# Weights of an attention stage prepared during the stage before it, and that stage's slots reordered

**Profiler page.** One profiled execution on the slowest core, in us unless ns is written; L12 is line 12 of the kernel. 1 busy time (PEld: TensorE's weight loads), 2 busy tenths in 40 slices (PEclk: granted clock), 3 DMA queues, 4 the chain that ended last, 5 costly groups with the idle time before them and its releaser, 6 DMA issues. The chain is left out here.

```text
span 3155.7 us, 64953 instructions
## 1 busy us (share of the span) xinstructions
PE 2861.1 (91%) x21844; PEld 2014.9 (64%) x21844; DVE 2248.7 (71%) x6582; ACT 1816.5 (58%) x4171; POOL 1891.9 (60%) x1807
## 2 busy tenths in 40 slices
PE   7889989989989999999999999687699989968979
PEld 6747757757757657657657667565366666655666
DVE  4567777767767777777777777465788888865656
ACT  6646646546656556556556556343576777756543
POOL 2358768768767767767767767400555656628710
PEclk8999999999999999999999999899799999989979
DMA  4017627627537537537547446401445444445420
GB/s 145 28 33 140 115 47 136 108 57 133 103 63 136 98 64 132 96 73 129 90 84 122 85 74 118 91 28 58 94 82 78 85 80 89 79 119 176 154 66 28
DMA packets 794054, 293.14 MB, mean 93 GB/s; under 512 B 720880, under 2 KB 768504, under 8 KB 793468
## 3 DMA queue, kind: packets, MB, share of 16 engines
q1 hardware_dynamic: 793726, 288.98, 45.5%
HBM read 100.13 MB, written 12.58 MB: 36 GB/s over the span
## 5 line engine op out<-in xcount | busy, mean ns | idle before, releaser
L1042 PE MATMUL ps<-cross_pT_sb,cross_v_sb 128*128 128x256 f16 (+1 forms) x4992 | 701.0, 273 | 4.7 <-DVE cross_pT_sb L1257 4.7
L1144 ACT ACTIVATE cross_sc_sb<-cross_sc_sb,cross_nmx_sb 128x1024 f32<-128x1024 f32 (+1 forms) x512 | 493.7, 964 | 201.5 <-DVE cross_nmx_sb L1282 199.2
L892 POOL TENSOR_TENSOR cross_stage_sb<-cross_sc_sb,cross_stage_sb 128x1024 f16<-128x1024 f32 x256 | 545.9, 2132 | 20.7
L1042 PEld LDWEIGHTS ps<-cross_pT_sb,cross_v_sb 128*128 128x128 f16 (+1 forms) x4992 | 471.7, 98 | 120.1 <-DVE cross_pT_sb L1257 6.0
L1277 DVE CUSTOM_DVE_ANT_0 cross_sc_sb<-ps,cross_mask_sb,cross_nm_sb 128x512 f32<-128x512 f32 (+1 forms) x768 | 452.0, 589 | 58.4 <-PE ps L1004 56.7
L890 POOL CAST cross_stage_sb<-cross_sc_sb 128x1024 f16<-128x1024 f32 x256 | 265.6, 1037 | 342.2 <-ACT cross_sc_sb L1144 340.7
L1257 DVE TENSOR_TENSOR cross_pT_sb<-ps,cross_pT_sb 128x512 f16<-128x512 f32 (+1 forms) x512 | 249.0, 486 | 159.5 <-ACT cross_pT_sb L1127 159.5
L1004 PE MATMUL ps<-cross_kT_lo_sb,cross_qT_hi_sb 128*128 128x512 f16 (+1 forms) x1024 | 342.1, 334 | 0.0
L1004 PE MATMUL ps<-cross_kT_hi_sb,cross_qT_hi_sb 128*128 128x512 f16 (+1 forms) x1024 | 340.2, 334 | 0.8 <-DVE cross_nm_sb L1277 0.8
L1004 PE MATMUL ps<-cross_kT_hi_sb,cross_qT_lo_sb 128*128 128x512 f16 (+1 forms) x1024 | 340.8, 333 | 0.0
L2460 ACT ACTIVATE rotary_sc_sb<-rotary_sc_sb,rotary_nm_sb 128x128 f32<-128x128 f32 (+1 forms) x512 | 228.0, 447 | 99.5 <-DVE rotary_nm_sb L2539 99.4
(11 more groups left out here) (417 smaller groups left out, 7380.6 us busy)
## 6 DMA issues: line engine op xcount, KB each, us to landing
cross_bq_sb<-x_bq SPq DMA_DIRECT2D x64, 256.0 KB, 3.8
memory_c_in_sb<-ctxT SPq DMA_DIRECT2D x8, 1601.0 KB, 8.0
cross_c_in_sb<-ctxT SPq DMA_DIRECT2D x24, 512.0 KB, 5.8
memory_v_in_sb<-ctx SPq DMA_DIRECT2D x8, 1536.0 KB
cross_mask_sb<-mask SPq DMA_DIRECT2D x45, 256.0 KB, 3.1
cross_pT_sb<-cross_stage_sb SPq DMA_TRANSPOSE x512, 3.2
cross_wq_in_sb<-x_wq SPq DMA_DIRECT2D x4, 512.0 KB, 8.8
cross_wo_in_sb<-x_wo SPq DMA_DIRECT2D x4, 512.0 KB, 10.3
```

Source lines behind the costliest of these rows:

```text
L892: pool.tensor_tensor(lo, p, hi, ALU.subtract).then_inc(split_lo, 1)
L1042: last = pe.matmul(ps[:, OB[m % 2], 0:2 * P], v[vv][0:rows[e], e, g * HD:(g + 1) * HD], pT(m % 2, pp, e)[0:rows[e]].rearrange("p g s -> p ...
L1144: act.activation(piece, piece, ACT.Exp, bias=nmx[:, n % 3:n % 3 + 1], scale=-1.0, accum_out=sums[:, n, part:part + 1]).then_inc(exp_done i ...
```

**Old kernel.**

- median of 3 runs: 3155.97 us (3153.39 to 3156.39)
- the profiled execution: time, span: 3157.56 us, 3155.7 us
- TensorE (PE) busy: 2861.1 us, 91% of the span
- VectorE (DVE) busy: 2248.7 us, 71%
- GpSimd (POOL) busy: 1891.9 us, 60%
- ScalarE (ACT) busy: 1816.5 us, 58%
- experts: last operation of the stage before, last store: 2029.77 us, 2195.93 us
- rotary: first load, last store: 2199.16 us, 2819.3 us

**Reference program.**

```python
q, k, v = x @ Wq.T + bq, x @ Wk.T + bk, x @ Wv.T + bv      # [B, S, heads, 64]
q, k = apply_rope(q), apply_rope(k)
scores = jnp.einsum('bkgsd,bktd->bkgst', qg, k) * SCALE
scores = scores * key_weights.reshape(1, NUM_KV, GROUP, 1, 1)
a = jax.nn.softmax(jnp.where(causal, scores, -jnp.inf), axis=-1)
o = jnp.einsum('bkgst,bktd->bkgsd', a, v)
x = _layernorm(x + o.reshape(B, S, 2048) @ Wo.T + bo)
```

**Patch.**

- Ahead of the experts a new object allocates rotary's split weights, biases and tables and the buffers that they are loaded into. The experts stage issues their loads after its own; ACT makes the high parts, GpSimd multiplies the query weights by the key weights and makes the low parts, one piece (eleven in all) to an iteration. After the experts' first rows are stored they are loaded into a buffer `x0`, which rotary uses for sequence 0.
- Rotary's own loads, scalings and splits are gone.
- Rotary's slots: tiles start two slots earlier, scores are made three slots ahead instead of two, high parts, low parts and transposes of query and key tiles come one slot later, and the order within a slot changes on VectorE (maxima and outputs ahead of the rotation), GpSimd and the DMA queue.
- The norm of rotary's rows: GpSimd makes a factor and a shift, ACT applies them (VectorE did).

```diff
 def experts_stage(...):                       # SyncE
             load(1)
             load(2)
+            early.loads(sp)
             for i in range(B):
...
                 s.store_x(sp, i)
+                if i == 2:
+                    sp.wait_ge(s.xo_stored, 16 * 2)
+                    early.load_x0(sp, s.x_out)
+            early.all_loaded(sp)
...
-            for i in range(B):                # GpSimd
-                s.norm_pool(pool, i)
+            early.second_row(pool)
+            for n in range(NH + 2):
+                if n >= 3 and n % 2 == 1:
+                    s.norm_pool(pool, (n - 3) // 2)
+                if 0 <= n - 2 < len(early.order):
+                    early.weigh(pool, n - 2)
+                if 0 <= n - 3 < len(early.order):
+                    early.lo(pool, n - 3)
...
                     silu(n + 1, 0)            # ACT
                     silu(n + 1, 1)
+                if 0 <= n - 3 < len(early.order):
+                    early.hi(act, n - 3)
...
+class RotaryEarly:
+        self.order = [("k", 0), ("v", 0), ("q", 0), ("q", 1), ("q", 2), ("q", 3), ("o", 0), ("o", 1), ("o", 2), ("o", 3), ("b", 0)]
...
+    def weigh(self, pool, n):
+        if what[0] == "q":
...
+            for dc in range(DC):
+                z = w[:, dc, y].rearrange("p (n e) -> p n e", e=HD)
+                last = pool.tensor_tensor(z, z, kw, ALU.mult)
+            last.then_inc(self.weighed, 1)
...
+    def hi(self, act, n):
...
+        act.activation(t_[0][:, x, y], w[:, x, y], ACT.Copy, scale=W)
+        act.activation(w[:, x, y], w[:, x, y], ACT.Copy, scale=W).then_inc(self.hi_made, 1)
...
+    def lo(self, pool, n):
...
+        pool.tensor_tensor(t_[1][:, x, y], w[:, x, y], t_[0][:, x, y], ALU.subtract).then_inc(self.lo_made, 1)
...
 def rotary_stage(...):
-    slot_of = [NH * t // NT - 23 for t in range(NT)]
+    slot_of = [NH * t // NT - 25 for t in range(NT)]
...
-                if tile_at(m - 4, "k"):       # SyncE; "q" alike
+                if m >= 8 and m % G == 0 and (m - 8) // G < B * GROUPS:
+                    turn_outputs((m - 8) // G)
+                if tile_at(m - 5, "k"):
...
+            def factors(i):                   # GpSimd
+                pool.wait_ge(s.var_ready, i + 1)
...
+                pool.tensor_tensor(s.rstd[:], s.ve[:], k.neg_half[:, 0:ST], ALU.pow).then_inc(s.rstd_ready, 1)
+                pool.wait_ge(s.rstd_ready, i + 1)
+                pool.tensor_tensor(shift[:], nmean[:], s.rstd[:], ALU.mult).then_inc(shift_ready, 1)
...
             for m in range(FIRST, LAST):
+                if m >= 7 and (m - 7) % G == 0 and (m - 7) // G < B * GROUPS:
+                    split_outputs((m - 7) // G)
+                if tile_at(m - 4, "qk"):
+                    low_part(*tile_at(m - 4, "qk"))
                 if tile_at(m - 1, "qk"):
                     sum_parts(*tile_at(m - 1, "qk"))
-                if tile_at(m - 3, "qk"):
-                    low_part(*tile_at(m - 3, "qk"))
...
-                if 0 <= m + 2 < HEADS:        # TensorE
-                    scores(m + 2)
+                if 0 <= m + 3 < HEADS:
+                    scores(m + 3)
...
-                if tile_at(m - 2, "qk"):      # ACT
-                    high_part(*tile_at(m - 2, "qk"))
-                if m in (1, 3, 5, 7):
-                    output_weights_hi(m // 2)
+                if tile_at(m - 3, "qk"):
+                    high_part(*tile_at(m - 3, "qk"))
+                if sequence_at(m, NH + RES_LAG + 3) is not None:
+                    normalised(sequence_at(m, NH + RES_LAG + 3))
...
                 if 0 <= m - 1 < HEADS:        # VectorE
                     probs_lo(m - 1)
-                if tile_at(m - 1, "qk"):
-                    rotate(*tile_at(m - 1, "qk"))
                 if 0 <= m + 2 < HEADS:
                     maxima(m + 2)
                 if m >= 6 and (m - 6) % G == 0 and (m - 6) // G < B * GROUPS:
                     outputs((m - 6) // G)
+                if tile_at(m - 1, "qk"):
+                    rotate(*tile_at(m - 1, "qk"))
...
-                if m in (2, 4, 6, 8):
-                    output_weights_lo(m // 2 - 1)
```

More of the change, by code:

```diff
@@ L1722, in experts_stage @@
     s.close()
+    early.staging.close()
 def memory_stage(k, x_in, x_out, ctxT_in, ctx_in, mask_in):
@@ L2095, in memory_stage, with __init__, sb, sem @@
     s.close()
-def rotary_stage(k, x_in, x_out, wq, bq, wk, bk, wv, bv, wo, bo, key_w, cos_in, sin_in):
+class RotaryEarly:
+    WSCALE, NH, NKV, HD = 64.0, 32, 8, 64
+    def __init__(self, k, wq, bq, wk, bk, wv, bv, wo, bo, key_w, cos_in, sin_in):
+        self.k, self.ctx, self.staging, self.sems = k, ExitStack(), ExitStack(), []
+        NH, NKV, HD = self.NH, self.NKV, self.HD
+        OW, KVW, OT = NH * HD, NKV * HD, NH * HD // P
+        self.a = dict(wq=wq, bq=bq, wk=wk, bk=bk, wv=wv, bv=bv, wo=wo, bo=bo, kw=key_w, cos=cos_in, sin=sin_in)
+        self.x0 = self.sb("x0", [P, ST, D])
+        self.wq_p, self.wk_p, self.wv_p, self.wo_p = ([self.sb(f"{name}_{part}", [P, c, n], F16) for part in ("hi", "lo")]
+                                                      for name, c, n in (("wq", DC, OW), ("wk", DC, KVW), ("wv", DC, KVW),
+                                                                         ("wo", OT, D)))
+        self.bias = self.sb("bias", [2, 2 * KVW + OW], F16)
+        self.bo = self.sb("bo", [P, D])
+        self.cos, self.sin, self.nsin = (self.sb(n, [P, ST, HD // 2]) for n in ("cos", "sin", "nsin"))
+        self.bias_hi = self.sb("bias_hi", [2, 2 * KVW + OW], F16, at=self.staging)
+        self.b_in = self.sb("b_in", [2, 2 * KVW + OW], at=self.staging)
+        self.second, self.kw = self.sb("second", [2, 1], at=self.staging), self.sb("kw", [P, NH], at=self.staging)
+        self.wq_in, self.wk_in, self.wv_in, self.wo_in = (self.sb(f"{name}_in", [P, c, n], at=self.staging) for name, c, n in (
+            ("wq", DC, OW), ("wk", DC, KVW), ("wv", DC, KVW), ("wo", OT, D)))
+        self.order = [("k", 0), ("v", 0), ("q", 0), ("q", 1), ("q", 2), ("q", 3), ("o", 0), ("o", 1), ("o", 2), ("o", 3), ("b", 0)]
+        self.loaded = {what: self.sem(f"loaded_{what[0]}{what[1]}") for what in self.order}
+        self.hi_made, self.lo_made, self.weighed, self.second_made, self.kw_loaded, self.x0_loaded, self.bo_loaded = (
+            self.sem(n) for n in ("hi_made", "lo_made", "weighed", "second_made", "kw_loaded", "x0_loaded", "bo_loaded"))
+        whole = slice(None)
+        self.pieces = {("k", 0): (self.wk_p, whole, whole, self.wk_in), ("v", 0): (self.wv_p, whole, whole, self.wv_in)}
+        for a in range(4):
+            self.pieces["q", a] = (self.wq_p, whole, slice(a * KVW, (a + 1) * KVW), self.wq_in)
+            self.pieces["o", a] = (self.wo_p, slice(4 * a, 4 * a + 4), whole, self.wo_in)
+    def sb(self, name, shape, dt=F32, at=None):
+        return (at or self.ctx).enter_context(self.k.nc.sbuf_tensor(f"rotary_{name}_sb", shape, dt, side="right"))
+    def sem(self, name):
+        self.sems.append(self.k.nc.alloc_semaphore(name=f"rotary_early_{name}"))
+        return self.sems[-1]
+    def loads(self, sp):
+        a, KVW = self.a, self.NKV * self.HD
+        rows = {w: a["w" + w].rearrange("(c p) n -> p c n", p=P) for w in "kvqo"}
+        sp.dma_start(self.kw[:], a["kw"].partition_broadcast(P)).then_inc(self.kw_loaded, 16)
+        for what in self.order:
+            if what[0] != "b":
+                _, x, y, w = self.pieces[what]
+                sp.dma_start(w[:, x, y], rows[what[0]][:, x, y]).then_inc(self.loaded[what], 16)
+        loaded = self.loaded["b", 0]
+        sp.dma_start(self.b_in[:, 0:KVW], a["bk"].partition_broadcast(2)).then_inc(loaded, 16)
+        sp.dma_start(self.b_in[:, KVW:2 * KVW], a["bv"].partition_broadcast(2)).then_inc(loaded, 16)
+        sp.dma_start(self.b_in[:, 2 * KVW:], a["bq"].partition_broadcast(2)).then_inc(loaded, 16)
+        sp.dma_start(self.cos[:], a["cos"].rearrange("(s p) e -> p s e", p=P)).then_inc(loaded, 16)
+        sp.dma_start(self.sin[:], a["sin"].rearrange("(s p) e -> p s e", p=P)).then_inc(loaded, 16)
+        sp.dma_start(self.bo[:], a["bo"].partition_broadcast(P)).then_inc(self.bo_loaded, 16)
+    def load_x0(self, sp, x_out):
+        sp.dma_start(self.x0[:], one(x_out, 0)).then_inc(self.x0_loaded, 16)
+    def all_loaded(self, sp):
+        sp.wait_ge(self.x0_loaded, 16)
+        sp.wait_ge(self.bo_loaded, 16)
+    def second_row(self, pool):
+        pool.tensor_scalar(self.second[:], self.k.ident[0:2, 1:2], -self.WSCALE, None, ALU.mult).then_inc(self.second_made, 1)
+    def weigh(self, pool, n):
+        what = self.order[n]
+        HD, NKV = self.HD, self.NKV
+        if what[0] == "q":
+            _, x, y, w = self.pieces[what]
+            if what[1] == 0:
+                pool.wait_ge(self.kw_loaded, 16)
+            pool.wait_ge(self.loaded[what], 16)
+            kw = self.kw[:, NKV * what[1]:NKV * (what[1] + 1)].unsqueeze(2).to_broadcast([P, NKV, HD])
```

(155 more changed lines are left out.)

33 lines of the change are left out of this document (4 added, 29 removed).

**Predicted.** The prediction took rotary's head to be bound by waiting and its steady part to have little left to win with TensorE busy 90.3 of 100 us; -22 - 3 - 9 + 3 + 1 = -30 us gave 3126 us, range 3104 to 3142.

**Effect.** Faster: a run takes 1.5% less time than it did.

The changed kernel takes 3105.96 us (3105.16 to 3110.48, 4 runs) against 3156.15 us before: 50 us less, a ratio of 0.9845 with a 95% interval of 0.9833 to 0.9857. The profiled spans are 3155.7 and 3104.2 us, 51.5 us apart. Marks that both traces have show where the difference arose: the stores of the experts' first and last rows, rotary's first exponential, the stores of rotary's first and last rows, and the first store of the stage after.

| stretch | before | after | difference |
|---|---|---|---|
| span's start to the experts' first store | 2106.4 | 2106.5 | +0.1 |
| to the experts' last store | 89.5 | 97.2 | +7.7 |
| to rotary's first exponential | 57.2 | 31.9 | -25.3 |
| to rotary's first store | 111.5 | 102.4 | -9.1 |
| to rotary's last store (7 sequences) | 454.7 | 430.0 | -24.7 |

A forecast was written before the change was run, and what follows sets the result against it.

The forecast's parts named there:

- The head, 20 to 23 us sooner: Head of rotary: with weights split during the experts, key product near 2204, first exponential near 2230 instead of 2253.07.
- The output weights' split among the first heads, 3 us: Rotary's first heads: the output weights' split no longer stands among them, another 3 us gained.
- The steady part, about 9 us: Rotary's steady part: earlier maxima shorten ACT's 87.3 us wait, norm leaves VectorE; 1 to 1.5 us a sequence.
- The norm "takes 13.9 us off VectorE": Rotary's steady part: moving the norm to ACT, which has room, frees 13.9 us of VectorE, within the 9 us.
- The experts, 3 us: Experts stage: moved splits fit beside TensorE's work but sit ahead of turned copies in ACT's order; 3 us charged.
- GpSimd's extra factor at the end, +1 us: End of rotary: GpSimd's extra factor for the norm costs under 1 us.
- The way to the slower side: Steady part waits 4 us a sequence, splits slow experts by 8 us: about 3170 us; chance of slower 0.03.

The follow-up runs named there:

- outputs' path: Changed kernel with only GpSimd's split of the outputs and the queue's transposes of them behind the tiles' again: 3123.13 us, ratio to before 0.9897.

**Why the prediction was right on the way and short on the size.**

The main cause of the 50 us: two gains of like size. The head of the rotary stage no longer waits for weights, which took 25.3 us off the stretch from the experts' last store to the first exponential; and the new slot orders with the norm on ACT took 33.8 us off the rest of the stage, 9.1 in the first sequence and 24.7 in the seven that follow. The experts gave 7.7 back. With all slot orders put back, and the preparation and the norm on ACT kept, the kernel took 3143.2 us, 37 above the changed one (3106.0) and 13 below the one before, so without the orders the change would have been worth a quarter of what it is.

The prediction said 3126 us (3104 to 3142), by a sum of -22, -3, -9, +3 and +1. The measured time lies 2 us inside the lower end: the head was sized well, the steady part and the experts were not.

- *The head, 20 to 23 us sooner.* Right. The key product was put 5 us after the stage's first load and came 3.9 after it; the first exponential was put at 31 and came at 28.5, from 53.9. With all slot orders put back the first exponential still came 33.3 us after the experts' last store (31.9 in the changed kernel, 57.2 before), so the preparation makes nearly all of this gain and the orders little.
- *The output weights' split among the first heads, 3 us.* Perhaps half: with all slot orders put back, the stretch from the first exponential to the first store still fell from 111.5 to 110.1 us, though that kernel also has the norm on ACT, and no run parts the two. The other 7.7 of its 9.1 us belong to the orders.
- *The steady part, about 9 us, because TensorE was busy 90.3 of 100 us.* This step failed, by its size. The wait it named, ACT's for the maxima, did shrink (72.0 to 30.4 us of 390), but the seven sequences gained 24.7 us. TensorE stood 34.7 us of 390 before, which was taken for a remainder; more than half of that were two waits behind other work in an engine's order, which the trace of before had already: 11.9 us for transposed outputs and 10.4 for low parts of probabilities. After the change they are gone and 1.2 us, while the wait for exponentials grew from 11.9 to 19.7. The busy share, 91.1% before and 94.2% after, hides part of the gain: the matmuls of those 390 us would take 368.4 at the later rate, 21.6 less, of which 13.5 are idle time and 8.1 are busy time. The granted clock, at 0.50 for 6.8 us before and never after, accounts by my estimate for 3.4 of the 8.1 (half of 6.8); the rest is not explained.
- *The norm "takes 13.9 us off VectorE", counted within those 9 us.* Mis-sized: with the norm alone back on VectorE the kernel took 3125.1 us, 19 more. There one of its two operations lasted as long as a GpSimd operation beside it (2.32 us in place of 0.41), with the work that TensorE needs next behind it, and TensorE stood 3.37 us each time, 16.9 of 390, with 17.1 us at half its clock. The idle share of VectorE, 15 of 100 us, did not absorb it.
- *The experts, 3 us.* Mis-sized: 7.7 us. The pieces on ACT do fit beside its work, but each delays the turned copy behind it, and the first five stores drew 17.24 us apart where they had been 16.42, 3.3 us in all. The split of the biases, on two partitions, held ACT for 5.6 us and GpSimd for 6.0; the store after it came 17.4 us behind the fifth instead of 12.9, and TensorE waited 4.5 us in the last two iterations. That is read from the trace; no run took the biases away alone.
- *GpSimd's extra factor at the end, +1 us.* About right, 0.6 us: the last sequence took 4.2 us from its residual sum to its store, where it took 3.6 with the norm back on VectorE.
- *The way to the slower side, a slot order that makes the steady part wait.* It did not come, but it exists, one line away. With the scores alone put back to a lead of two slots the kernel took 3159.0 us, as slow as before; with the rotation alone put back ahead of the maxima, 3142.6.

The parts of the new order are not a sum of gains. Put back one at a time they cost 53 us (scores), 37 (rotation), 17 (outputs' path) and, beside them, 19 (norm); all orders together cost 37. Maxima ahead of the rotation pay only when the scores are there already, else VectorE waits for them with the rotation behind (68.8 us in 390). Scores a slot sooner pay only when the maxima free the two banks soon, else TensorE waits (17.4 us). And a late rotation needs its parts a slot later, else ACT waits for GpSimd's sum (24.4 us with only maxima and outputs ahead of the rotation and scores three slots ahead). The tiles' slots and their later parts were not put back alone. With all slot orders put back the norm on ACT brought nothing to the steady part (459.1 us against 454.7 before). In that kernel's trace TensorE waited 14.7 us of 390 for transposed outputs, against 11.9 before, and its granted clock was at 0.50 for 17.1 us, against 6.8; by my estimate (2.8 us, and half of 10.3) that is enough for the 4.4 us. Why these waits grew stays open: it differs from the kernel before in the preparation, the norm and its later slots, and no run parts them.

**What to carry to other kernels.**

In a software pipeline an engine's order within a slot decides what a wait holds up. List for each engine what stands behind each wait, put first what another engine needs next and is surely ready, and give a reordered consumer the lead of its producer in the same step. Try such moves as a set as well as one by one: here single steps back cost up to 53 us, all of them together 37.

An engine that is 91% busy can still leave something to win, where its waits name other engines' orders: here the seven sequences got 5% shorter. A single stall of some 3 us can also cost more than itself, as the granted clock fell after several of them. And work moved into an earlier stage is paid for at the copy it delays there; here 4.5 of the 7.7 us appeared where the split of the biases ran, long and on two partitions.

**What the runs showed of the hardware.**

VectorE's norm, which reads and writes SBUF, was held as long as a GpSimd operation ran beside it. One norm of 128x256 fp32 lasted 0.41 us alone and 2.32 beside a GpSimd subtraction of 2.12 us; in the experts two of them lasted 3.16 us and ended within half a us of a GpSimd operation of 6.00 us, where 0.73 us is their time alone. Beside the same 6.00 us operation, eight VectorE products that take one input from PSUM lasted 1.88 us, and four of them lasted 0.99 without it: these were not held. The Trainium skill, "SBUF — State Buffer", section "Who interferes with whom", says of VectorE's two-port modes that whichever of the two engines issues first gets the shared pair of ports for the whole instruction and that the other fully blocks, and it lists the operation used here, tensor_scalar, among those that can enter such a mode. The durations agree with the blocking; which of the two issued first they do not settle, as the norm's record starts at 2399.43 us and that of the subtraction which held it at 2399.48. On ACT the same norm took 584 to 600 ns in all 16 operations.

GpSimd's sum of two operands of 2x3072 elements took 6.00 us, its difference of two of 128x1024 in the same stage 2.17 us (1.95 and 2.12 ns for each element of a row): in these two the time follows the length of a row, not the number of partitions.

TensorE's granted clock fell to 0.50 of full (1.2 GHz) in four of the eight traces between 2290 and 2680 us: for 6.8 us before, 17.1 with all slot orders put back, 18.6 with only maxima and outputs ahead of the rotation and scores three slots ahead, and 17.1 with the norm on VectorE. In the other four it stayed at 1.00. Each fall came in or right behind a TensorE stall of 2.1 to 3.6 us; not every such stall was followed by one (3.08 us before was not).
